# Attention steps 1 to 7: the shift ahead of the variance matmuls, and in steps 1 to 3 the guard and its keys ahead of the squares

## The edit

On TensorE, `shift(s + 1)` of steps 1 to 7 stands right behind the V unit, ahead of the two variances; in steps 1 to 3 `guard(n - 1)`, which stood ahead of the last value unit, follows that shift, and so stands ahead of the variances too. On GpSimd, in steps 1 to 3 `guard_keys(n - 1)` stands ahead of the two squares. Steps 4 to 7 keep the places of the guard and of its keys. No operation is added or removed.

```diff
                 if s == 0:
                     guard(n - 1)
+                else:
+                    e.wait_ge(s_cr, s + 2)
+                    shift(s + 1)
+                if 0 < s < 4:
+                    guard(n - 1)
                 var(n, 0)
                 var(n, 1)
-                if s:
-                    e.wait_ge(s_cr, s + 2)
-                    shift(s + 1)
                 pv(s, 0)
                 pv(s, 1)
                 if s in FOLD:
                     fold(FOLD.index(s))
-                if s:
+                if s >= 4:
                     guard(n - 1)
                 pv(s, 2)
...
                     mask(s, 0)
                     mask(s, 1)
+                    if 0 < s < 4:
+                        guard_keys(m1)
                     if 0 < s < 8:
                         square(n, 0)
                         square(n, 1)
-                    if s:
+                    if s >= 4:
                         guard_keys(m1)
```

## The program it belongs to

```python
q, k, v = split_heads(x @ W_qkv + b_qkv)          # 16 heads, D = 64
q = layernorm(q) * q_gamma + q_beta               # over D
k = layernorm(k) * k_gamma + k_beta
scores = q @ k.T / sqrt(64)
scores = where((col > row) | (row - col >= 512), -inf, scores)
a = softmax(scores) @ v
x = layernorm(x + a @ W_out + b_out)              # over the width
xq = activation_quant(rms_norm(x))                # int8 per token
x = layernorm(x + xq @ (w_int8 * weight_scale).T + bias)
```

## Baseline

| | |
|---|---|
| time, median of 3 runs | 514.68 us (514.61 to 515.62) |
| the profiled execution | 514.48 us, span 512.9 us on core 3 |
| spans of cores 0 to 7 | 512.8, 512.8, 510.3, 512.9, 509.7, 510.8, 509.7, 512.5 us |
| mean granted TensorE clock of cores 0 to 7 | 0.971, 0.976, 0.979, 0.972, 0.982, 0.985, 0.985, 0.976 |
| TensorE matmuls busy | 452.9 us (88%) |
| VectorE, ScalarE, GpSimd busy | 366.2, 366.3, 348.8 us |
| chain that ended last | TensorE 73%, VectorE 7%, GpSimd 5%, ScalarE 4% |

### Its profile

How to read it: one execution, slowest core, us unless ns; L and a number is a source line. 1 busy time by engine, 2 the same in 40 slices (tenths; PEclk the granted TensorE clock), 3 DMA queues, 4 the chain that set the end, 5 groups by cost and what they waited for, 6 DMA issues and landing times.

```text
span 512.9 us, 10653 instructions; the slowest of 8 cores (509.7 to 512.9 us)
## 1 busy us (share of the span) xinstructions
PE 452.9 (88%) x2994; PEld 201.4 (39%) x2994; DVE 366.2 (71%) x612; ACT 366.3 (71%) x503; POOL 348.8 (68%) x415
## 2 busy tenths in 40 slices
PE   0589788988999999999999999999999987989672
PEld 0233333434444444444444444444444433434231
DVE  3597677565566778866776788866677778755975
ACT  1566777766768888867778888866788887654563
POOL 0255897665777778877777777878777777655340
PEclk9989999999999999999999999999999999889798
DMA  8997698094000000632220000022220100332104
GB/s 227 309 267 226 126 234 154 12 156 81 1 2 1 22 15 8 104 104 84 83 84 1 22 22 23 7 97 84 83 83 1 23 22 22 103 127 80 42 0 165
DMA packets 20792, 42.42 MB, mean 83 GB/s; under 512 B 13568, under 2 KB 13824, under 8 KB 18688
## 3 DMA queue, kind: packets, MB, share of 16 engines
q1 hardware_dynamic: 19584, 32.82, 20.0%
q0 software_dynamic: 1152, 8.91, 10.7%
HBM read 39.11 MB, written 8.39 MB: 93 GB/s over the span
## 4 chain that ended last, share of the span: by engine, by line
PE 73%; issue 7%; DVE 7%; POOL 5%; ACT 4%; DMA 3%; SPq 1%; DVEq 0%; ACTq 0%; POOLq 0%
PE d L360 19%; PE ov L482 13%; PE d L426 9%; PE d L414 9%; PE d L438 8%; PE sc L455 7%; DMA wf_s<-wqk 3%; PE sc L637 3%; PE sc L383 2%; POOL bd L1328 2%; POOL sqk L1290 2%; PE d L391 2%; PE d L399 1%; DVE stats L964 1%; POOL pT L1302 1%
## 5 line engine op out<-in xcount | busy, mean ns | idle before, releaser
L1302 POOL TENSOR_TENSOR pT<-pT,cb_s 128x256 bf16<-128x256 bf16 x176 | 145.4, 843 | 70.2 <-ACT pT L1085 70.1
L1085 ACT ACTIVATE pT<-sc 128x1024 bf16<-128x1024 f32 x136 | 133.2, 1020 | 34.1 <-PE sc L455 21.2
L360 PE MATMUL d<-xT,wqk_s 128*128 128x512 bf16 x464 | 105.5, 379 | 5.9 <-DVE bo_s L911 3.2
L1328 POOL TENSOR_SCALAR bd<-kT,hv 128x63 bf16<-128x63 bf16 (+1 forms) x128 | 62.7, 502 | 39.2 <-DVE kT L722 39.2
L482 PE MATMUL ov<-pT,vt 128*64 128x512 bf16 (+1 forms) x448 | 67.3, 313 | 2.8 <-POOL pT L1302 2.2
L360 PEld LDWEIGHTS d<-xT,wqk_s 128*128 128x128 bf16 x464 | 43.1, 97 | 60.6 <-issue 12.9
L482 PE MATMUL ov<-pT,ones 128*64 128x512 bf16 (+1 forms) x448 | 60.8, 304 | 0.0
L414 PE MATMUL d<-wv_s,xT 128*128 128x512 bf16 x224 | 53.2, 380 | 0.0
L1074 ACT ACTIVATE lnv<-sc,hv 128x1024 f32<-128x1024 f32 x30 | 33.4, 1113 | 24.0 <-PE sc L383 23.4
L455 PE MATMUL sc<-qa,kT 64*128 64x512 bf16 (+1 forms) x448 | 47.4, 304 | 1.6 <-ACT pT L1085 1.5
L438 PE MATMUL d<-wf_s,q8T 128*128 128x512 bf16 x192 | 47.3, 390 | 0.1
(11 more groups left out here) (116 smaller groups left out, 737.8 us busy)
## 6 DMA issues: line engine op xcount, KB each, us to landing
xh<-x SPq DMA_DIRECT2D x16, 512.0 KB, 3.4
out<-xh SPq DMA_DIRECT2D x16, 512.0 KB, 2.7
xh<-wqk SPq DMA_DIRECT2D x4, 1024.0 KB, 10.9
wf_s<-wqk SPq DMA_DIRECT2D x4, 1024.0 KB, 14.1
xT<-xT POOLq DMA_DIRECT2D x3, 1024.0 KB, 10.7
wo_s<-xT SPq DMA_DIRECT2D x2, 1024.0 KB, 11.7
wo_s<-wv SPq DMA_DIRECT2D x4, 512.0 KB, 12.6
wo_s<-wo POOLq DMA_DIRECT2D x1, 2048.0 KB, 22.4
```

The costliest lines, as they stand in the source:

```text
L360: m = e.matmul(z_bank(n, i), wqk[:, c, k, i * 128:(i + 1) * 128], xT[g % 2][:, k, :], start=(k == 0), stop=(k == 7))
L1085: e.activation(out=pT[k % 4], in_=sc[sc_index(p, u)], func=AF.Exp).then_inc(s_exp, 1)
L1302: return e.tensor_mul(both(t, c0, c1), both(t, c0, c1), mb)
L1328: m = e.tensor_scalar(out=dst[:, i0:i1, :], in0=src[:, at[i0]:at[i0] + i1 - i0, 0:NKEY], scalar1=gkh[h], scalar2=kaph[h], op0=ALU.mult, op ...
```

## A guess before measuring

The prediction took GpSimd to pace TensorE in steps 1 to 3. Step effects summed to about +0.2 us, with a likeliest clock gain of 0.7 us, giving 514.2 us, range 512.0 to 516.4.

## Timing with the edit

About level: a run takes 0.43% more time than it did.

| | before | changed |
|---|---|---|
| time, median | 514.91 us | 517.06 us (516.79 to 517.66) |
| ratio to before, 95% interval | 1 | 1.0043 (1.0027 to 1.0059) |
| profiled execution: time, span | 514.48, 512.9 us (core 3) | 516.79, 515.3 us (core 7) |
| TensorE matmuls busy on that core | 452.9 us | 451.8 us |

The change makes the kernel slower by about 2.2 us; TensorE's busy time did not grow, so the loss is waiting. Executions in the chip's slower state (one of the kernel before, at 523.81 us) are left out of every ratio. Of the profiled cores, the one that sets the span (3 before, 7 after) enters step 1 at 57.5 instead of 56.8 us, spends 80.3 instead of 76.9 us in steps 1 to 7, and 377.5 instead of 379.2 us on all that follows: 3.5 us are lost in the changed steps and 1.7 us come back far behind them.

A forecast was written before the change was run, and what follows sets the result against it.

The forecast's parts named there:

- Gives about as much back: Steps 2 and 3: shift, 0.38 us guard and its 0.28 us wait, now ahead, roughly offset the second variance's 1.2 us delay.
- steps 2 and 3 come out near zero: Steps 2 and 3 on TensorE: the later second variance and the work moved ahead of it roughly cancel.
- A loss of about 0.8 us in step 1: Step 1: about 0.8 us lost, since squares were less disturbed and the variance waited less there before.
- Some of the clock's drop may vanish: TensorE's clock, 0.88 on core 3 in step 3: shorter waits might gain up to 2 us, likeliest 0.7 us.
- The earlier shift takes 0.58 us away in step 4: Step 4 on TensorE: earlier shift frees bank d1 sooner, removing the guard's 0.58 us wait for the shifted queries.
- The strongest way to the other side: Steps 1 to 3: squares stay disturbed by VectorE, each step loses a further microsecond, lower clock spreads; 517 us.

## Looking back

### Why the kernel became slower, and where the prediction failed

**The main cause.** In steps 1 to 3 GpSimd builds the guard's keys ahead of the squares. It can't start on them before ScalarE has written kT, and then takes 1.8 to 2.2 us, so the squares and the variances that need them come later. In the kernel before, the second variance started 7.0 us (step 1) and 8.2 us (step 2) after the step's first exponentials; in the changed kernel it is 9.3 us in both, on every core. ScalarE takes the variance's logarithm and root ahead of the next step's exponentials, so the delay goes on into the next step. These three steps grew from 10.24, 11.44 and 11.62 us to 11.52, 13.07 and 12.24 us, with a lower clock from the end of step 1 on two cores and of step 2 on the others. With three of the four key instructions left out, and every order unchanged, the second variance came 8.0 us after the exponentials, the three steps came to 10.17, 10.64 and 10.61 us and the time to 513.65 us, against 517.06 us for the whole change and 514.9 us before. That takes 1.33 us of GpSimd's work out of each step and brings the variance 1.36 us forward. The wait for ScalarE is the smaller part: with ScalarE writing kT early enough, so that GpSimd never waited for it, the time was 516.16 us. But there the guard's keys ran beside VectorE's centring and mostly took 2.7 to 2.8 us, and the second variance of step 2 still came 9.2 us after the exponentials, so the wait's own price isn't separated cleanly.

**The parts of the change.** Moving the shift alone took the kernel to 512.47 us (0.9951, interval 0.9936 to 0.9967), a gain. The guard's move on TensorE added to the shift's, without GpSimd's, gave 518.83 us (1.0070), as the guard then waits in front of the variances for keys that come behind the squares. GpSimd's move alone gave 523.84 us (1.0178). All together gave 517.06 us. So the two halves of the guard's move soften each other, but together they still cost some 4.6 us on top of the shift alone.

**"Gives about as much back", so that "steps 2 and 3 come out near zero": the step that failed.** The prediction let the second variance of step 2 come 1.2 us later, and set against it about the same time that TensorE would save behind that variance, as the shift and the guard now stand ahead of it. The delay was priced right: from the exponentials to the second variance it was 8.16 us before and 9.32 us after, 1.16 us more. In part that was luck: kT ended 0.56 us sooner after the exponentials, and what the prediction left out used that up, the 0.25 us between ScalarE's end and GpSimd's start and the keys' 2.15 instead of 1.77 us. What failed is the return. TensorE did save 1.04 us, from 2.74 us between the second variance and the next scores to 1.70 us at full clock. But ScalarE needs 2.75 us from the second variance to the next exponentials, for the logarithm and the root, and before it was 3.28 us, so only 0.53 us came back. That makes 0.63 us, and with TensorE's waits filled by extra matmuls, at full clock, steps 2 and 3 were indeed 0.62 us longer than before (12.06 and 12.05 against 11.44 and 11.43 us). The other 1.0 us of step 2's 1.63 us is the clock, which the prediction had entered as a gain alone: the stretch that takes 1.70 us at full clock took 2.70 us in step 2.

**"A loss of about 0.8 us in step 1": right in kind, too small.** It was 1.28 us on TensorE. GpSimd stood idle 1.49 us for kT and worked 1.83 us on the guard's keys, and got back 0.99 us only, as the second square took 1.03 instead of 2.02 us; so the second variance came 2.33 us later, and TensorE saved 1.04 us behind it. Another 0.5 us went on into step 2, whose exponentials started 1.05 instead of 0.55 us after the scores.

**"Some of the clock's drop may vanish": wrong way.** The prediction hoped that shorter waits would raise a clock that had cost four cores up to 2 us. Before, four cores were granted 0.86 to 0.90 from 78.5 to 91 us and four 1.00, and the four took 1.1 to 1.2 us longer in steps 1 to 7 (76.8 to 76.9 against 75.7 us). After the change all eight had 0.86 to 0.90. TensorE's idle time in steps 1 to 3 had grown from 5.3 to 8.5 us. With eight extra matmuls in the waits of each of these steps the clock was 1.00 on all cores from 67 us on, and steps 1 to 7 took 78.1 instead of 79.9 us, but step 1 and step 2 remained 1.1 and 0.6 us longer than before. So the clock adds to the loss in these steps and is not its origin. In time the filled kernel gained 0.35 us only (516.71 us). The Trainium skill, "TensorE: Matmul & The Clock Gate", Part 1, says that the chip sets TensorE's clock by how busy the engine has lately been; the filled run agrees, with 1.00 against 0.86.

**"The earlier shift takes 0.58 us away in step 4": not on TensorE, and the shift's gain lay elsewhere.** In the changed kernel step 4 took 9.89 instead of 9.46 us, and at full clock, with the waits filled, 9.78 instead of 9.32 us. Step 4 pays there for a delay of step 3: its exponentials started 1.49 us after the scores, before it was 0.55 us. From its exponentials to the next ones step 4 took 8.85 instead of 9.33 us, which is near the gain forecast. With the shift moved alone, step 4 took 9.12 us, against 9.32 us for the cores whose clock stayed at 1.00 before, as the guard then waited 0.28 us for its keys. The larger gain of the shift by itself was in steps 2 and 3, 0.58 us each at full clock (10.86 against 11.44 us in step 2) and more where the clock had been lower, which the prediction did not see: VectorE got the shift 1.7 us earlier in step 1 and 2.9 us earlier in step 2, began the next normalisation 1.4 us earlier, its centring was over before the second square began, and that square took 1.03 instead of 2.02 us. Steps 5 and 6, which the prediction left as they were, also became 0.23 and 0.16 us shorter.

**"The strongest way to the other side": right outcome, wrong reason.** It named squares that stay disturbed and a lower clock that spreads, for 517 us. The lower clock did spread, to all eight cores. But the squares were undisturbed, 1.03 us each; their place behind the keys was the cause, so that the time came out as named is luck.

**What came back, and what stays open.** The slowest core lost 3.5 us in steps 1 to 7, but the kernel only about 2.2 us. From the last guard to the end it took 77.3 us on the slowest core before and 75.6 us after. In that stretch, from 435 to 450 us, the core's clock was 0.89 before and 1.00 after. In the trace of before, the four cores with 0.89 there took 378.9 to 380.1 us from step 8 to the end, and the three with 1.00 377.8 to 377.9 us, so that clock goes with about as much as came back. Nothing in the change touches those instructions. The clock there differs from core to core and from variant to variant, and no run set it by itself, so why it was higher here isn't settled. The times of the variants carry this difference too; the lengths of steps 1 to 7 don't (76.25 us before, 79.85 us changed, 73.92 us with the shift moved alone, 74.07 us with a quarter of the keys).

### What to carry to other kernels

When a queue is reordered, price the moved work at its new place: its own time, the time until its input is there and the handover, against everything that hangs on the work it now delays. What one engine saves behind a late result comes back only as far as no other engine needs that time: ask on each engine what starts the next step. A wait that is filled with work whose input comes late becomes a longer wait. Time a change of several moves apart by its moves: here one of them gained 0.5% by itself and the others hid it.

### What the hardware showed beyond expectation

A square of 128x512 on GpSimd took 1.03 us by itself and 2.02 to 2.05 us where it began while VectorE's centring, which reads two tensors from SBUF, was running for another microsecond or more; the guard's keys took 1.77 us away from a centring and 2.74 us beside one. Where the centring began second, the square kept its 1.03 us and the centring took longer: in the trace of before, core 3, the square at 61.12 us took 1.03 us and the centring that began at 61.59 us 1.65 instead of 1.22 us. In steps 1 to 4 of all the traces here every square that began before the centring beside it took about 1.0 us, and every square that began during one 1.5 to 2.1 us. Beside the product of the attention output, which reads one of its operands from PSUM, a square kept its 1.03 us (61.12 us in the trace of before, with that product from 60.98 us on). The Trainium skill, "GPSIMD Engine Reference", section 1 "Specifications", says that GpSimd shares its SBUF interfaces with VectorE and that instructions of VectorE with two SBUF inputs contend; the trace agrees. So shifting VectorE's centring 1.3 us forward in step 2 made a GpSimd instruction twice as fast, and steps 2 and 3, where that happened, made 1.16 of the 1.75 us that the shift gained in steps 1 to 7 at full clock (75.67 to 73.92 us).
